# Second expert layer: gates repeated over the partitions by DMA and multiplied on POOL, in place of a gate matmul and a VectorE multiply

**Trace summary.** One profiled execution on the slowest core, in us unless ns is written; L12 is line 12 of the kernel. 1 busy time (PEld: TensorE's weight loads), 2 busy tenths in 40 slices (PEclk: granted clock), 3 DMA queues, 4 the chain that ended last, 5 costly groups with the idle time before them and its releaser, 6 DMA issues.

```text
span 1880.8 us, 29767 instructions
## 1 busy us (share of the span) xinstructions
PE 1754.2 (93%) x8296; PEld 1148.5 (61%) x8296; DVE 1510.5 (80%) x2853; ACT 1077.8 (57%) x1458; POOL 110.0 (6%) x68
## 2 busy tenths in 40 slices
PE   5677699999999956999999999999999999999999
PEld 3555478888888845455555555555555546777776
DVE  6787788888888876888888888888888847888887
ACT  2323367777776743266666666666666675545554
POOL 0221200000000032300000000000000000000000
PEclk8877899999999976699999999999999999999999
DMA  6000000000000031000000000000100001001000
GB/s 184 3 0 3 3 4 1 0 0 0 0 0 0 0 109 68 18 30 30 29 29 28 23 24 20 29 29 29 29 29 29 30 13 25 21 22 26 22 18 17
DMA packets 48169, 45.98 MB, mean 24 GB/s; under 512 B 26656, under 2 KB 37232, under 8 KB 47744
## 3 DMA queue, kind: packets, MB, share of 16 engines
q1 hardware_dynamic: 48128, 45.49, 8.1%
HBM read 29.40 MB, written 15.47 MB: 24 GB/s over the span
## 4 chain that ended last, share of the span: by engine, by line
PE 58%; DVE 1%; DMA 0%; ACT 0%; issue 0%; DVEq 0%; SPq 0%; ACTq 0%
PE PD L1289 14%; PE PC L1303 11%; PE PA L1276 7%; PE PB L1276 6%; PE PD L1303 4%; PE PC L320 2%; PE PC L322 2%; PE PC L321 2%; PE PB L320 2%; PE PA L320 2%; PE PA L322 2%; PE PB L321 1%; PE PB L322 1%; PE PA L321 1%; DVE MX L844 1%; PE PD L1380 1%
## 5 line engine op out<-in xcount | busy, mean ns | idle before, releaser
L844 DVE TENSOR_REDUCE MX<-PC 128x1 f32<-128x512 f32 x704 | 459.5, 683 | 104.3 <-PE PC L1303 104.3
L1033 ACT ACTIVATE EX<-PA 128x1024 f32<-128x1024 f32 x256 | 262.4, 1025 | 284.3 <-PE PA L1276 255.9
L1303 PE MATMUL PC<-R,L 96*128 96x512 f32 x704 | 296.8, 447 | 2.2 <-ACT GTT L1025 2.0
L1289 PE MATMUL PD<-EX,VA 128*32 128x512 f32 x2048 | 273.6, 606 | 0.6 <-ACT EX L1033 0.6
L1033 ACT ACTIVATE EX<-PB 128x1024 f32<-128x1024 f32 x256 | 260.5, 1018 | 0.2 <-PE PB L1276 0.2
L1303 PEld LDWEIGHTS PC<-R,L 96*128 96x128 f32 x704 | 128.6, 193 | 181.5 <-DVE MX L844 162.8
L844 DVE TENSOR_REDUCE MX<-PD 128x1 f32<-128x512 f32 x320 | 217.9, 681 | 19.0 <-PE PD L1303 19.0
L726 DVE TENSOR_TENSOR HL<-HF,HH 128x512 fp32r<-128x512 f32 (+1 forms) x264 | 180.6, 685 | 1.0 <-ACT HH L983 0.2
L1073 ACT ACTIVATE S<-PA,COL 128x512 f32<-128x512 f32 x128 | 88.2, 689 | 148.3 <-PE PA L322 148.1
L983 ACT ACTIVATE HH<-HF 128x512 fp32r<-128x512 f32 (+1 forms) x264 | 164.3, 623 | 8.1 <-DVE HF L746 8.1
L1276 PE MATMUL PA<-R,L 104*128 104x512 f32 x512 | 163.7, 401 | 0.0
(11 more groups left out here) (258 smaller groups left out, 2892.0 us busy)
## 6 DMA issues: line engine op xcount, KB each, us to landing
od<-OSB SPq DMA_DIRECT2D x32, 256.0 KB, 2.0
R<-phd SPq DMA_DIRECT2D x32, 128.0 KB
L<-phd SPq DMA_DIRECT2D x128, 32.0 KB
WUL_RAW<-in_w_up SPq DMA_DIRECT2D x1, 2080.0 KB, 10.5
X<-in_x SPq DMA_DIRECT2D x4, 512.0 KB, 7.1
W1R<-in_w SPq DMA_DIRECT2D x2, 1024.0 KB, 6.7
phd<-PH SPq DMA_DIRECT2D x4, 512.0 KB, 2.7
pld<-PL SPq DMA_DIRECT2D x4, 512.0 KB, 3.5
```

What stands on the lines that cost most here:

```text
L844: nc.vector.tensor_reduce(MX[gp][:, half, j, c4, h:h + 1], mb, AX.X, ALU.max).then_inc(sem["red"], 1)
L1033: fn(EX1[(2 * k + pair) % 4][:], (PA, PB)[pair][:], ACT.Exp, scale=SCALE).then_inc(sem["exq"], 1)
L1289: last = mm(bank(7)[32 * j:32 * j + 32, :], VA[par][:, kc, j, :], EX1[(2 * k + j // 2) % 4][:, TB * (j % 2):TB * (j % 2) + TB], start=(kc ...
L1303: mm(mb, L[gp][0:MR, j, P * c:P * c + P], R[gp][0:MR, TB * h:TB * h + TB], start=True, stop=True).then_inc(sem["mx"], 1)
```

**Starting point.**

| what | value |
|---|---|
| time, median of 3 runs | 1882.69 us (1880.67 to 1883.31) |
| profiled execution: span from its first to its last instruction | 1880.8 us |
| mean granted TensorE clock | 0.954 |
| busy share of the span | PE 93%, DVE 80%, ACT 57%, POOL 6% |
| mean of one in the second expert layer: `AH` 744 ns, `HF1` 688, `HL1` 702 (median 685) on DVE; `S1` 689, `HH1` 622 on ACT | 128 of each |
| chain that ended last | PE 58%, DVE 1%, others near 0 |

**Reference program.**

```python
def _L1_ffn_ref(x, gate_w, gate_b, w0, b0, w1, b1, w2, b2):
    E, TOP_K, D, H = (8, 2, 128, 256)
    ...
    logits = xt @ gate_w.T + gate_b
    top_v, top_i = jax.lax.top_k(logits, TOP_K)
    h0 = jnp.einsum('td,ehd->eth', xt, w0) + b0[:, None, :]
    h1 = jnp.einsum('td,ehd->eth', xt, w1) + b1[:, None, :]
    act = h0 * jax.nn.silu(h1)
    out_all = jnp.einsum('eth,edh->etd', act, w2) + b2[:, None, :]
    out_te = jnp.transpose(out_all, (1, 0, 2))
    sel = jnp.take_along_axis(out_te, top_i[:, :, None], axis=1)
    w = jax.nn.softmax(top_v, axis=-1)[:, :, None]
    out = (w * sel).sum(axis=1)
...
xn = _layernorm(x, axis=-1)
x = x + _L1_attn_ref(xn, ...) + _L1_ffn_ref(xn, ...)
```

**Change tried.** The gates are kept in fp32 in eight rows instead of a high and a low part in sixteen; they are stored to DRAM once, and ScalarE's queue brings one row back for each expert and tile, repeated over the 128 partitions (four buffers `GB1`). POOL multiplies `AH` by it, and VectorE no longer does. The gate matmul goes. The product of bias `b2` and the gates is one fp32 matmul instead of two on split factors. `HF1` has four buffers instead of two, VectorE makes the low part two units behind `AH` instead of one, and POOL makes `ON` after its tenth unit.

```diff
@@ -248,20 +248,20 @@
         REC = sb("ffn1x", "REC", [P, 2 * HG, NI])
         DEN = sb("ffn1x", "DEN", [P, NI])
         RD = sb("ffn1x", "RD", [P, NI])
-        B2R = sb("ffn1c", "B2R", [16, D])
-        B2H = sb("ffn1c", "B2H", [16, D], R32)
-        B2L = sb("ffn1c", "B2L", [16, D], R32)
+        B2 = sb("ffn1c", "B2", [E1, D])
         S1 = [sb("ffn1w", f"S1{i}", [P, TB]) for i in range(2)]
         AH = [sb("ffn1w", f"AH{i}", [P, TB]) for i in range(2)]
         HH1 = [sb("ffn1v", f"HH1{i}", [P, TB], R32) for i in range(4)]
         HL1 = [sb("ffn1x", f"HL1{i}", [P, TB], R32) for i in range(4)]
-        GTT = sb("gates1", "GTT", [16, T], R32)
+        GTT = sb("gates1", "GTT", [E1, T])
         ON = sb("ffn1w", "ON", [P, TB])
         Y2 = sb("ffn1w", "Y2", [P, TB])
-        HF1 = [sb("ffn1w", f"HF1{i}", [P, TB]) for i in range(2)]
+        HF1 = [sb("ffn1w", f"HF1{i}", [P, TB]) for i in range(4)]
+        GB1 = [sb("ffn1x", f"GB1{i}", [P, TB]) for i in range(GBS)]
         FIN = sb("ffn1x", "FIN", [P, 4, D])
 
 
+        gd = nc.dram_tensor("gd", [E1, T], F32)
         phd = nc.dram_tensor("phd", [NG * 32, N], F32)
         pld = nc.dram_tensor("pld", [NG * 32, N], F32)
         od = nc.dram_tensor("od", [NG * HG, 32, N], F32)
...
@@ -412,6 +412,8 @@
                 sp.dma_start(od[bass.ds(g * HG, HG), :, TB * half:TB * half + TB].rearrange("h r q -> (h r) q"),
                              OSB[half][:]).then_inc(sem[OD_W[half]], 16)
 
+            sp.wait_ge(sem["gt"], nth(0, 3))
+            sp.dma_start(gd[:], GTT[:]).then_inc(sem["gd_w"], 16)
             maxima(0, 0, 0, PRO_T0)
             with sp.Fori(0, NG // 2 - 1) as i:
                 for par in range(2):
...
@@ -528,11 +531,23 @@
                     value_columns(i * 2 + (par + 1), 1 - par)
             value_columns(NG - 1, 1)
 
-            with pool.Fori(0, NT) as n:
+            def heads_out(n):
+
                 pool.wait_ge(sem["pj"], n + 1)
                 pool.wait_ge(sem["ot_in"], n * (4 * HG * 16) + 4 * HG * 16)
                 pool.tensor_tensor(ON[:], OT[:].rearrange("p h i -> p (h i)"), REC[:].rearrange("p h i -> p (h i)"),
                                    ALU.mult).then_inc(sem["on"], 1)
+
+            with pool.Fori(0, NT) as n:
+                for p in range(U1):
+                    e = p // 2
+                    pool.wait_ge(sem["ah"], nth_free(n * U1, p))
+                    if p % 2 == 0:
+                        pool.wait_ge(sem[f"gb{e % GBS}"], n * (E1 // GBS * 16) + 16 * (e // GBS + 1))
+                    pool.wait_ge(sem["lo1"], nth_free(n * U1, p - 4))
+                    pool.tensor_tensor(HF1[p % 4][:], AH[p % 2][:], GB1[e % GBS][:], ALU.mult).then_inc(sem["hf1"], 1)
+                    if p == ON_AT:
+                        heads_out(n)
 
         def norm_stats(e, pre, x_of, n):
 
...
@@ -781,36 +795,32 @@
...
                 nc.vector.reciprocal(GSUM[:, 1, :], GSUM[:, 0, :]).then_inc(sem["route2"], 1)
-                dve.wait_ge(sem["route2"], nth(b * 10, 7))
-                tt(GATE[:], GM[:], GSUM[:, 1, :].unsqueeze(2).to_broadcast([P, SB, E1]), ALU.mult).then_inc(sem["route2"], 1)
-                dve.wait_ge(sem["route2"], nth(b * 10, 8))
-                cp(GS[:, bass.ds(b * SB, SB), 0:E1], GATE[:]).then_inc(sem["route2"], 1)
-                dve.wait_ge(sem["route2"], nth(b * 10, 9))
-                tt(GS[:, bass.ds(b * SB, SB), E1:2 * E1], GATE[:], GS[:, bass.ds(b * SB, SB), 0:E1],
-                   ALU.subtract).then_inc(sem["gs"], 1)
+                dve.wait_ge(sem["route2"], nth(b * 8, 7))
+                tt(GS[:, bass.ds(b * SB, SB), :], GM[:], GSUM[:, 1, :].unsqueeze(2).to_broadcast([P, SB, E1]),
+                   ALU.mult).then_inc(sem["gs"], 1)
 
                 dve.wait_ge(sem["vp"], nth(b))
...
@@ -869,7 +879,7 @@
                 u = q % U1
                 dve.wait_ge(sem["hi1"], nth_free(n * U1, q))
                 dve.wait_ge(sem["dn1"], nth_free(n * U1, q - 4))
-                tt(HL1[u % 4][:], HF1[u % 2][:], HH1[u % 4][:], ALU.subtract).then_inc(sem["lo1"], 1)
+                tt(HL1[u % 4][:], HF1[u % 4][:], HH1[u % 4][:], ALU.subtract).then_inc(sem["lo1"], 1)
 
             def finish(n):
 
...
@@ -882,17 +892,13 @@
                 u0 = n * U1
                 for p in range(U1):
                     dve.wait_ge(sem["s1"], nth_free(u0, p))
-                    dve.wait_ge(sem["hf1"], nth_free(u0, before(p, 2, U1)))
+                    dve.wait_ge(sem["hf1"], nth_free(u0, p - 2))
                     dve.wait_ge(sem["h0"], nth_free(u0, p))
                     nc.vector.scalar_tensor_tensor(
                         out=AH[p % 2][:], in0=bank(2 + p % 2), scalar=COL1[:, 2 + p:3 + p], in1=S1[p % 2][:],
                         op0=ALU.add, op1=ALU.mult).then_inc(sem["ah"], 1)
-                    dve.wait_ge(sem["ah"], nth_free(u0, p))
-                    dve.wait_ge(sem["bg"], nth_free(n * E1, p // 2))
-                    dve.wait_ge(sem["lo1"], nth_free(u0, before(p, 2, U1)))
-                    tt(HF1[p % 2][:], AH[p % 2][:], bank((4, 7)[p // 2 % 2]), ALU.mult).then_inc(sem["hf1"], 1)
-                    if p >= 1 or not first:
-                        low_half(n, p - 1)
+                    if p >= 2 or not first:
+                        low_half(n, p - 2)
                     if p == 1:
                         dve.wait_ge(sem["den_in"], n * 16 + 16)
                         dve.wait_ge(sem["rd_w"], n * 16 + 16)
...
@@ -903,6 +909,7 @@
             expert_tile(0, True)
             with dve.Fori(0, NT - 1) as i:
                 expert_tile(i + 1, False)
+            low_half(NT, -2)
             low_half(NT, -1)
             finish(NT - 1)
 
...
@@ -1022,7 +1029,7 @@
             batch2(B - 1, False)
             act.wait_ge(sem["gstp"], nth())
             for k, t in ((2, PC), (3, PD), (0, PA), (1, PB)):
-                fn(GTT[:, N * k:N * k + N], t[0:2 * E1, :], copy).then_inc(sem["gt"], 1)
+                fn(GTT[:, N * k:N * k + N], t[0:E1, :], copy).then_inc(sem["gt"], 1)
 
 
             def exps(s, k):
...
@@ -1057,13 +1064,18 @@
                 u = q % U1
                 act.wait_ge(sem["hf1"], nth_free(n * U1, q))
                 act.wait_ge(sem["dn1"], nth_free(n * U1, q - 4))
-                fn(HH1[u % 4][:], HF1[u % 2][:], copy).then_inc(sem["hi1"], 1)
+                fn(HH1[u % 4][:], HF1[u % 4][:], copy).then_inc(sem["hi1"], 1)
 
             def sums_out(n):
                 act.wait_ge(sem["dn1"], nth_free(n * U1, U1 - 1))
                 fn(Y2[:], bank(5), ACT.Identity, bias=COL1[:, 1:2]).then_inc(sem["y2s"], 1)
 
-            def expert_tile(n, first):
+            def load_gates(n, e):
+
+                act.dma_start(GB1[e % GBS][:], gd[e:e + 1, bass.ds(n * TB, TB)].partition_broadcast(P)
+                              ).then_inc(sem[f"gb{e % GBS}"], 16)
+
+            def expert_tile(n, first, last):
                 u0 = n * U1
                 for p in range(U1):
                     if p == LAG1 and not first:
...
@@ -1073,16 +1085,24 @@
                     fn(S1[p % 2][:], bank(p % 2), ACT.Silu, bias=COL1[:, 2 + U1 + p:3 + U1 + p]).then_inc(sem["s1"], 1)
                     if p >= 1 or not first:
                         high_half(n, p - 1)
-
-            expert_tile(0, True)
-            with act.Fori(0, NT - 1) as i:
-                expert_tile(i + 1, False)
+                    e = p // 2 - 1 + GBS
+                    if p % 2 == 0 and (p > 0 or not first) and (e < E1 or not last):
+                        act.wait_ge(sem["hf1"], nth_free(u0, p - 1))
+                        load_gates(n + e // E1, e % E1)
+
+            act.wait_ge(sem["gd_w"], 16)
+            for e in range(GBS):
+                load_gates(0, e)
+            expert_tile(0, True, False)
+            with act.Fori(0, NT - 2) as i:
+                expert_tile(i + 1, False, False)
+            expert_tile(NT - 1, False, True)
             high_half(NT, -1)
             sums_out(NT - 1)
 
         @block.tensor
         def _(pe):
-            for name in ("up", "bc", "down", "sc", "mx", "h1", "h0", "bg", "dn1"):
+            for name in ("up", "bc", "down", "sc", "mx", "h1", "h0", "dn1"):
                 pe.sem_inc(sem[name], CREDIT)
             pe.sem_inc(sem["av"], AV0)
             pe.sem_inc(sem["pj"], 1)
...
@@ -1346,8 +1366,7 @@
                     pe.wait_ge(sem["y2s"], nth_free(n, -1))
                     pe.sem_inc(sem["passed"], 1)
                     gates = GTT[:, bass.ds(n * TB, TB)]
-                    mm(bank(5), B2H[:], gates, start=True, stop=False)
-                    mm(bank(5), B2L[:], gates, start=False, stop=False)
+                    mm(bank(5), B2[:], gates, start=True, stop=False)
                 if q == PROJECT_AT:
 
                     pe.wait_ge(sem["on"], nth(n, 1))
...
@@ -1373,12 +1392,6 @@
                     mm3(bank(p % 2), (W1H[:, 0, c], W1L[:, 0, c]), (xh, xl), True, True).then_inc(sem["h1"], 1)
```

(62 more changed lines are left out.)

**After the run.** New time over old: 0.9836, so faster.

The changed kernel takes 1851.14 us (median of 4 runs, 1848.84 to 1853.43) against 1882.1 us before (with a fourth run added to the three above): a ratio of 0.9836, 95% interval 0.9822 to 0.9849. It is 1.6% faster, 31 us; 1856 us was forecast, in a range from 1843 to 1884.

The account below looks back on a forecast made before the run. The prediction took TensorE to bound the kernel: 40 us for removed gate matmuls, less 3 for the bias matmul, 3 for first loads and last multiply, 7 for POOL's loop, gives 27 us saved: 1856 us, range 1843 to 1884.

Parts of the forecast that it names:

- TensorE sets the time of the stage: Around the change, TensorE was taken to set the time, busy all 40.00 us of one tile of 512 tokens.
- 64 gate matmuls off the path: In TensorE's stream: each removed gate matmul saves 0.43 us plus delay on the next, 64 × 0.63 = 40.3 us.
- VectorE's relief of no worth by itself: On VectorE: losing a 0.69 us multiply per unit (half an expert) was claimed to gain nothing by itself.
- The bias matmul: On TensorE's path: one full fp32 matmul at 0.86 us for two at about 0.23, eight times, adds 3 us.
- A loop of waits through POOL's multiply, ScalarE's copy and silu and VectorE's `AH`: Between engines: 3.7 to 4.3 us with handoffs for two units, against TensorE's 4.14; 7 us allowed as loss.
- The opposite order, every subtraction held: VectorE held by POOL's multiplies: 2.54 us per unit, tile 41 to 42 us, about 1896 us; chance of slower 0.13.
- First gate loads and a longer last multiply: The first gate transfers and the lengthened last multiply were together allowed 3 us of added time on the path.

**Why the prediction was right.**

The main cause of the gain is that the gate matmul left TensorE's stream. With 64 matmuls of its shape put back into the changed kernel, and nothing else changed, the time rose from 1851.1 to 1887.5 us, above the 1882.1 of before.

- **TensorE sets the time of the stage: right.** TensorE was busy in all of 40 us before and in 39.92 after. Adding up the chain after the change gives the tile: 144 matmuls at 0.2276 us are 32.8, the attention projection 0.86, the bias matmul with what it costs behind it 1.36, the transposes 0.44: 35.4 us. Measured are 35.4 us per tile, against 39.7 before.
- **64 gate matmuls off the path, each with 0.43 us of its own and 0.20 us on the matmul behind it, 40 us in all: right.** Put back, they cost 36.4 us. About 4 us are missing to the full 40, because once a tile the bias matmul then follows on a 16-row matmul and costs 0.5 us less. With 128 rows instead of 16 the matmuls put back cost 0.23 us each in the chain and nothing on the matmul behind, and matmuls of 16 rows that followed one another in the kernel before cost 0.23 and 0.24 us. So 0.40 of the 0.63 us is the change from 128 rows to 16 and back. The Trainium skill, "TensorEngine Tiling (Array Packing)", section "Key Properties", says that a change of tiling mode drains TensorE; no run here shows whether a matmul of 16 rows among others of 128 is such a change, but a drain at each change would fit the 0.40 us of the pair.
- **VectorE's relief of no worth by itself: right.** With the multiply on VectorE, from the transferred gates and without the gate matmul, a tile took 35.3 us, with VectorE busy 37.6 of 40 us. With the multiply on POOL but the matmuls put back it took 40.1 us, 0.4 more than before; that is the fp32 bias matmul, which behind a 16-row matmul cost 0.86 us against 0.47 for the two before, and it leaves nothing for the relief.
- **The bias matmul: under-sized, 3 us forecast, about 7 measured.** It was priced like the attention projection, another fp32 matmul, at 0.86 us. But it has 8 rows and stands among matmuls of 128: it cost 0.07 + 1.09 us and 0.20 us on the matmul behind it, against 0.47 for the two it replaced, 0.9 us more in each of eight tiles. The two had followed directly on a gate matmul of 16 rows, so with the gate matmuls gone the bias matmul pays for a change of rows of its own.
- **A loop of waits through POOL's multiply, ScalarE's copy and silu and VectorE's `AH`, 7 us allowed: none of it appeared in a tile's period.** POOL's multiply did exclude VectorE's subtraction (1.67 us instead of 1.28 alone, and the subtraction 1.59 instead of 0.68 where POOL was first), but in the chain of a tile in the middle of the stage there is no other engine than TensorE. The subtraction mostly starts 0.16 to 0.43 us ahead of the multiply, so that it is POOL that is stretched: the multiply waits for `AH` (82 waits between 1580 and 1800 us, 48.7 us in all), while the subtraction, whose data are two units old, shows no wait for another engine there; POOL was busy for 30.6 of 40 us and had the room. The opposite order, every subtraction held, was the way to a slower kernel that the forecast named; it came about for two of the 16 subtractions of a tile, 1.59 and 1.12 us, and they did not reach the chain.
- **First gate loads and a longer last multiply, 3 us allowed: about 4 lost at the start of the stage and 0.7 at its end.** The first tile gained nothing: from the last attention output to the first tile's projection it took 36.2 us before (1557.4 to 1593.6) and 36.3 after (1554.7 to 1591.0), where a later tile gained 4.24. In the changed kernel's profile the last store of attention results took 6.01 us beside the gate transfers instead of 4.36. After TensorE's wait of 1.28 us for `AH`, which hangs on that store, its granted clock averaged 0.63 over 4 us, and seven matmuls in the chain took 0.43 us instead of 0.23: with two more slowed in part, 1.6 us. And two of the tile's eight gate matmuls had stood ahead of that wait, where leaving them out gains nothing. Holding three of the four transfers back until that store had landed took 1854.0 us, no less than the changed kernel: the store fell to 3.87 us, and the load behind it, now beside the transfers, rose from 2.27 to 4.79. What a start without this meeting is worth stays open. From the last projection to the end it took 9.0 us before and 9.7 after; there the chain does run through POOL's multiply (1.67 us) and a held subtraction (1.61).
- **Not forecast: the stage began 2.7 us earlier** (last attention output at 1554.7 instead of 1557.4 us). It ranged from 1554.7 to 1557.2 in five kernels whose work up to there is the same, so this is mostly the spread from run to run, and no gain of the change is shown in it.

In sum the profiled span fell by 31.6 us: seven tiles gave 29.7, the earlier start 2.7, and the first tile and the tail took 0.8 back. The forecast of 27 us came near 31 partly by luck, as its errors went against each other: the 7 us for POOL's loop were not needed, the bias matmul cost 4 us and the start and end of the stage about 2 us more than allowed, and the 2.7 us of the earlier start, mostly spread, were in no term.

**What to carry to other kernels.**

When one engine fills a stage, price a removed instruction by its step in the chain of waits and by what the instruction behind it gets back; here that was 0.63 us for a matmul of 0.23. A matmul with few rows in a stream of 128-row matmuls is dear because of the change: with all 128 rows filled the matmul cost 0.23 us instead of 0.63, and nothing had to move to another engine. That was measured on matmuls whose result is not read; a gate matmul filled up with zero rows was not run. Removing a small matmul can also make its neighbour dearer, as the bias matmul shows. Work moved to POOL beside VectorE instructions with two SBUF inputs was free here because POOL, stretched, still had room under TensorE (30.6 of 40 us).

**What was not expected of the hardware.**

- An fp32 matmul of 512 columns cost 0.86 us with 128 rows, and 0.07 + 1.09 us with 8 rows plus 0.20 us on its successor; directly behind a matmul of 16 rows the 8-row one cost 0.86 us too.
- POOL and VectorE exclude each other for nearly a whole instruction, in the order of their start: the multiply of 1.28 us took 1.67, the subtraction of 0.68 took 1.59. `AH`, with one input in PSUM, kept its 0.75 us.
- A gate row of 2 KB repeated over 128 partitions (256 KB in all) took 3.2 us to land in the median; four of them beside a 256 KB store on the other queue took that store from 4.36 to 6.01 us.
